# Deformable convolution and mixture of experts on one core: bands in two parts of 28 and 4, 128-row blocks, W1 and b2 copied by VectorE, W2 read in place

## The diff under test

1. The bands are split into a part of 28 and a part of 4. Each part has its own counts (`seen`, `seen2`), its own half of each expert's region, its own paddings and its own plan. Part one's plan is computed in the turns of bands 30 and 31, on 128 partitions, and turned onto one partition by PE.
2. Blocks have 128 rows: 63 for part one and 15 for part two, 78 in all, in place of 39 of 256. The first blocks stand between the routing steps of the last bands. The stage is written out without loops; `rows_in` and `y` have 16 slots, the other buffers 6.
3. The DMA that copied the weights is gone. VectorE copies W1, b1 and b2 (386 words a partition) from `w_all` to `w_blk` five blocks ahead; W2 is read by PE from `w_all` at an address held in a register. DVE and PE read the experts of the blocks packed eight to a word and unpack them with register instructions.
4. `keep_dest` is gone: the send takes the destinations from `rows_in`.
5. Groups 0 to 6 of the results are loaded back when the 63 blocks of part one have been sent; the last group when all have. A group is one DMA with 2 KB pieces in place of two with 512 B pieces; x1 and the output have the matching layout.
6. The exponentials and shares of the gate move from before the blocks to blocks 10 to 18.

The core of the diff:

```diff
-BLOCK = 256
-SUBS = BLOCK // P
+BLOCK = P
+SPLIT = 28
+PART_BANDS = (SPLIT, BANDS - SPLIT)
...
+PART_BLOCKS = tuple((2 * P * n + EXPERTS * (BLOCK - 1)) // BLOCK for n in PART_BANDS)
...
-RING = 4
...
+RING = 6
+AHEAD = RING - 1
+ROWS = 16
...
+            def write_paddings(part):
+
+                sp.wait_ge(s.plan_step, part * PLAN_LINKS + 2)
                 _, rows = nc.values_load_multi_w_load_instructions(
+                    pad_row[0:1, part, :], engines=[mybir.EngineType.SP], min_val=0, max_val=IDLE_ROW)
+                for row in rows:
...
+            def load_rows(i, row):
+                slot, uses = i % ROWS, i // ROWS
+                at_least(sp, sent[slot], 16 * uses)
+                sp.dma_start(rows_in[:, slot, :], routed[bass.ds(row, BLOCK), :]).then_inc(rows_arrived[slot], 16)
...
+            write_paddings(0)
+            sp.wait_ge(s.idle_written, 16)
             sp.wait_ge(s.plan_ready, 1)
...
+            rows = first_rows(0, 0)
+            part_written(0)
+            for i in range(FIRST_BLOCKS):
+                if i > 0 and i % PACK == 0:
+                    rows = first_rows(0, i)
+                load_rows(i, rows[i % PACK])
+                if i == 26:
+                    write_paddings(1)
+            sp.wait_ge(s.plan_ready, 2)
+            part_written(1)
+            for j in range(PART_BLOCKS[1]):
...
+            all_sent(sp, FIRST_BLOCKS)
+            for g in range(FIRST_BACKS):
                 load_back(g)
...
+            for g in range(BACKS):
+                if g == FIRST_BACKS:
+                    all_sent(sp, BLOCKS)
+                sp.wait_ge(s.out_ready, g + 1)
+                sp.dma_start(out[:, g * GB:(g + 1) * GB, :], x1[:, g * GB:(g + 1) * GB, :]).then_inc(s.stored, 16)
...
+            def send(i):
+                slot = i % ROWS
+                pool.wait_ge(s.y_done, i + 1)
+                nc.gpsimd.indirect_dma_start(
+                    result, bass.IndirectOffsetOnAxis(rows_in[:, slot, C:C + 1].bitcast(U32), 0), y[:, slot, :],
+                    None, bounds_check=2 * P * BANDS - 1, oob_is_err=False
+                ).then_inc(sent[slot], 16)
...
                 scatter(BANDS - 2, 0, 2)
+                send(0)
                 scatter(BANDS - 1, 1, 3)
...
+            for g in range(BACKS):
+                if g == FIRST_BACKS:
+                    all_sent(act, BLOCKS)
+                    for h in range(FIRST_BACKS, BACKS):
+                        act.dma_start(y_back(h), result[0:2 * P * BANDS, :].rearrange(
+                            "(c p g b) d -> g p c (b d)", c=2, p=P, b=GB)[h]).then_inc(back_arrived[h], 16)
...
+            def copy_weights(i, expert):
+
+                slot = i % RING
+                at_least(dve, s.y_done, i - (RING - 1))
+                nc.vector.tensor_copy(w_blk[:, slot, :], w_all[:, expert, 0:W_KEPT]).then_inc(s.w_copied, 1)
+
+            def finish(i):
+                slot = i % RING
+                dve.wait_ge(s.y_psum2, i + 1)
+                at_least(dve, sent[i % ROWS], 16 * (i // ROWS))
...
+            for i in range(2, BLOCKS):
+                finish(i)
+                if i + AHEAD == FIRST_BLOCKS:
+                    experts_of += load_words(dve, DVE_KIND, 1, 0, SECOND_WORDS)
+                if i + AHEAD < BLOCKS:
+                    copy_weights(i + AHEAD, experts_of[i + AHEAD])
...
+            for g in range(BACKS):
+                combine(g)
...
+            def down(i, expert):
+                slot = i % RING
+                pe.wait_ge(s.h_ready, i * HALVES + HALVES)
+                for h in range(HALVES):
+                    last = nc.tensor.matmul(moe_bank[slot][:, 3 * BLOCK:4 * BLOCK], hid[:, slot, h, :],
+                                            w_all[:, expert, W_KEPT + h * C:W_KEPT + (h + 1) * C],
+                                            start=(h == 0), stop=(h == HALVES - 1))
+                last.then_inc(s.y_psum2, 1)
...
+            experts_of = load_words(pe, mybir.EngineType.PE, 0, 0, WORDS)[:FIRST_BLOCKS]
+            for i in range(3, BLOCKS):
+                if i == 12:
+                    turn_plan(1, BANDS)
+                if i == 40:
+                    experts_of += load_words(pe, mybir.EngineType.PE, 1, 0, SECOND_WORDS)
+                up(i)
+                if i + 2 < BLOCKS:
+                    transpose_rows(i + 2)
+                down(i - 1, experts_of[i - 1])
```

More of the change, by code:

```diff
@@ L847, in _ @@
[L847 to L857 removed]
+                evacuate_rows(0)
@@ L1122, in step @@
                         multiply(b, par, 2)
+                    if known and b == SPLIT + 3:
+                        for link in range(6, PLAN_LINKS):
+                            plan(0, link)
                     residual(b - 1, other, 0)
@@ L1134, in step @@
                     choose(b - 2, par, 5)
+                    if known and b == SPLIT + 2:
+                        for link in range(6):
+                            plan(0, link)
+                    if known and b == SPLIT + 3:
+                        plan(0, PLAN_LINKS)
+                        plan(0, PLAN_LINKS + 1)
                     normalise(b - 1, other, (q + 3) % QUEUED)
```

667 lines of the change are left out of this document (347 added, 320 removed).

## What the kernel has to compute

```
x = x + deformable_conv3x3(layernorm(x))      # offsets and mask from a plain 3x3 conv; 9 bilinear samples a pixel
t = layernorm(x)                              # 4096 tokens of 128
probs = softmax(t @ gate_w + gate_b)          # 8 experts
top 2 of 8; cw = their probabilities
out = x + sum over the chosen e of cw[e] * (gelu(t @ W1[e] + b1[e]) @ W2[e] + b2[e])     # 128 -> 256 -> 128
```

## Baseline

| | |
|---|---|
| median of 3 runs | 394.06 us |
| the profiled execution, its own time | 396.24 us |
| its span | 394.40 us |
| PE busy / weight loads | 307.0 / 261.2 us |
| DVE / ACT / POOL busy | 224.6 / 203.4 / 217.8 us |
| mean granted clock of TensorE | 0.913 |
| DMA traffic | 57.8 MB, 147 GB/s over the span |

### One profiled run, no edit

One profiled execution on the slowest core, in us unless ns is written; L12 is line 12 of the kernel. 1 busy time (PEld: TensorE's weight loads), 2 busy tenths in 40 slices (PEclk: granted clock), 3 DMA queues, 4 the chain that ended last, 5 costly groups with the idle time before them and its releaser, 6 DMA issues.

```text
span 394.4 us, 9789 instructions
## 1 busy us (share of the span) xinstructions
PE 307.0 (78%) x2395; PEld 261.2 (66%) x2395; DVE 224.6 (57%) x988; ACT 203.4 (52%) x526; POOL 217.8 (55%) x319
## 2 busy tenths in 40 slices
PE   0999599999999999999999984069889887885000
PEld 0365388888898888898888873048767676775000
DVE  2974347888888888888888775402122221222085
ACT  1254557667667766766766750324434443432053
POOL 5012232576776767777777545206777777777300
PEclk9999869999999999999999997559999999999555
DMA  8948822222222222222222100654768777771397
GB/s 212 272 131 239 318 75 85 84 97 101 88 97 93 97 89 91 96 93 91 92 92 96 53 28 28 167 168 156 231 202 252 222 229 237 234 227 63 94 316 229
DMA packets 50345, 57.83 MB, mean 147 GB/s; under 512 B 6892, under 2 KB 37999, under 8 KB 50320
## 3 DMA queue, kind: packets, MB, share of 16 engines
q1 hardware_dynamic: 43824, 48.12, 38.7%
q0 software_dynamic: 4544, 8.44, 6.6%
q10 hardware_dynamic: 1952, 0.99, 1.2%
HBM read 30.66 MB, written 14.97 MB: 116 GB/s over the span
## 4 chain that ended last, share of the span: by engine, by line
PE 51%; SPq 16%; issue 10%; ACT 8%; DMA 8%; POOL 2%; DVE 2%; ACTq 2%; POOLq 0%; DVEq 0%
PE bank L1367 18%; PE bank L1357 16%; ACT samp L765 7%; SPq L490 5%; PE bank L1272 5%; SPq L499 4%; SPq L505 3%; PE bank L1306 3%; DMA wide<-result 2%; DMA w_blk<-w_all 2%; POOL result L665 2%; PE bank L1284 2%; DMA result<-y,to 1%; PE bank L1478 1%; SPq L542 1%
## 5 line engine op out<-in xcount | busy, mean ns | idle before, releaser
L665 POOL DMA_INDIRECT result<-y,to x78 | 76.8, 985 | 41.9 <-DVE to L1215 23.0
L1367 PE MATMUL bank<-filt_sb,samp 128*128 128x128 f32 x576 | 77.0, 282 | 5.9 <-ACT samp L765 4.7
L1357 PE MATMUL bank<-S,xwin 100*128 100x144 f32 x512 | 79.8, 307 | 0.1
L604 POOL DMA_INDIRECT routed<-payload,slot x64 | 64.5, 1007 | 25.7 <-issue 15.0
L1367 PEld LDWEIGHTS bank<-filt_sb,samp 128*128 128x128 f32 x576 | 70.1, 194 | 11.2 <-ACT samp L765 9.8
L1357 PEld LDWEIGHTS bank<-S,xwin 100*128 100x128 f32 x512 | 69.4, 194 | 8.4 <-issue 7.3
L1223 DVE TENSOR_TENSOR y<-bank,w_blk 128x256 f32<-128x256 f32 x39 | 16.6, 425 | 79.9 <-PE bank L1487 76.8
L736 ACT ACTIVATE ysp<-bank 100x512 f32<-100x512 f32 (+1 forms) x96 | 46.7, 487 | 26.8 <-PE bank L1306 25.3
L932 DVE TENSOR_TENSOR S<-ysp,bank 100x512 f32<-100x512 f32 (+1 forms) x96 | 53.0, 553 | 9.8 <-ACT ysp L736 3.8
L765 ACT ACTIVATE samp<-bank 128x432 f32<-128x432 f32 (+1 forms) x96 | 47.2, 492 | 20.4 <-PE bank L1357 19.3
L1478 PE MATMUL bank<-rowsT,w_blk 128*128 128x256 f32 x156 | 45.0, 413 | 15.6 <-DMA w_blk<-w_all 13.7
(11 more groups left out here) (109 smaller groups left out, 433.8 us busy)
## 6 DMA issues: line engine op xcount, KB each, us to landing
w_blk<-w_all SPq DMA_DIRECT2D x39, 321.0 KB
xwin<-lines SPq DMA_DIRECT2D x64, 120.0 KB
xwin<-lines SPq DMA_DIRECT2D x32, 160.0 KB
rows_in<-routed SPq DMA_DIRECT2D x39, 129.0 KB, 2.6
wide<-result SPq DMA_DIRECT2D x16, 256.0 KB, 4.7
w_all<-in_experts SPq DMA_DIRECT2D x4, 642.0 KB, 7.5
out_tiles<-res SPq DMA_DIRECT2D x8, 256.0 KB, 4.6
wide<-in_x_rows SPq DMA_DIRECT2D x3, 512.0 KB, 9.2
```

Source lines behind the costliest of these rows:

```text
L604: nc.gpsimd.indirect_dma_start(routed, bass.IndirectOffsetOnAxis(slot[:, par, c2:c2 + 1], 0), payload[:, q, c2, :], None).then_inc((s.scat ...
L665: nc.gpsimd.indirect_dma_start(result, bass.IndirectOffsetOnAxis(to[:, slot, j:j + 1].bitcast(U32), 0), y[:, slot, j, :], None, bounds_che ...
L1357: last = nc.tensor.matmul(bank[5 + (par + g) % 2][:, i * TAPS * TT:(i + 1) * TAPS * TT], xwin[:, q, t, :], weights[:, t], start=True, stop ...
L1367: last = nc.tensor.matmul(bank[7][:, 0:C], samp[:, par, j, :], filt_sb[:, order[j], :], start=(j == 0), stop=(j == TAPS - 1))
```

## Forecast, written ahead of the run

POOL's 78 sends at 1.29 us each were taken as the bound. From a span of 394.4, 12.1 off the start and 15.1 off the tail gave 367.2, so 367 us, range 361 to 382.

## On the chip

Change in run time: -5.9%.

The changed kernel takes **370.96 us**, the median of four runs (369.93 to 371.80); the kernel before took 394.25 (393.71 to 394.98) on the same chip. The ratio is 0.9407, with a 95% interval of 0.9378 to 0.9436. The profiled execution of the changed kernel took 371.16, over a span of 369.3. The prediction was 367 with a range of 361 to 382, from a span of 367.2.

The account below looks back on a forecast made before the run.

Parts of the forecast that it names:

- the 1.1 of the sum: In the stream, PE's time per 128-row block, forecast at 1.1 us against POOL's 1.29 a send.
- hold-up: Behind the first blocks, PE and DVE reading packed experts and cold blocks at half clock: 2.5 us charged, bounds 0 and 6.
- the links: Part one's plan: 12 short DVE steps in bands 30 and 31, 0.2 us each, 2.3 put on the bands' path.
- the 2.3 + 4.7: Start of the sends: 2.3 us for the first rows to arrive, then 4.7 for block 0 at cold clock.
- the send of block 0 starts at 251.3, set by block 0: Start of the sends: rows arrive at 246.6, block 0 needs 4.7 us, so its send starts at 251.3.
- when the blocks are ahead of the sends: In the stream, ACT's exponentials and two table loads come once, behind block 12, with blocks ahead of the sends.
- SP's 9.7 us of paddings at block 26: In the stream, part two's paddings take SP 3.2 + 6.5 us; claimed hidden by its lead, otherwise up to 5 us.
- I take 0, since the copy has one source: In the stream, DVE's weight copy was claimed to lengthen a send by 0, within bounds 0 and 0.18 us.
- The row at 201.22: Profile row before the change: a scatter of 0.97 us, read as having a one-source DVE operation of 0.42 wholly inside it.
- The other row, 102.51: Profile row before the change: a scatter in the bands that took 1.11 us beside DVE operations with two SBUF sources.
- the 13.9 of the upper bound: In the stream, the most the copies might add to the sends, from the upper bound of 0.18 us a send.
- the copy shuts POOL out: Rival for the stream: each send pays a whole copy, 0.35 us or more, giving 394 to 410 us; chance 0.07.

Follow-up runs that it names:

- the second profile: The changed kernel itself, unedited, run again beside the other runs of a later group: 370.51 us (368.97 to 374.33).

## Afterwards

### Why the prediction was right or wrong

**Right: the bound and both gains.** POOL's 1.29 a send bounds the stream, and PE's block took 1.10 (median distance of two W1 starts from 285 to 334), the 1.1 of the sum. The tail lost 15.5 (forecast 15.1), the start 16.5 (forecast 14.6, less 2.5 for a hold-up). Undone one at a time, the early return cost 12.3 us of span and the split of the start 12.6. No rival's mechanism set the time as a whole.

**The start: sizes off, cancelling.** PE's last eight products of the bands start at 239.12 (L1428), before at 237.65 (L1367), so the bands end 1.5 later, where the links were put at 2.3. The paddings were out sooner, so rows were issued at 242.04, not 244.3. Block 0 took 249.14 - 242.04 = 7.1 with the landing, as the 2.3 + 4.7 had it (the terms listed for the 4.7 add up to 4.57). The step "the send of block 0 starts at 251.3, set by block 0" failed: POOL's late scatters of bands 29 and 30 set it, at 252.05. Send 1 came at 255.88 (255.2).

**The hold-up of 2.5 was not there.** After send 1, POOL had no gap for 17 us; the loads of packed experts did not show, and PE was back at full clock for most blocks from 249.8 (two, at 253.6 and 255.5, still took 1.06 for W1). A smaller form came later and from elsewhere: 0.86 us behind ScalarE's table loads. I had written that the exponentials come "when the blocks are ahead of the sends"; three were ready then, and in the second profile, with four, the same stall cost nothing, so the 0.86 is partly chance. That SP's 9.7 us of paddings at block 26 would hide came out for the sends (SP issued no rows for 8.2 us, 270.5 to 278.6), but by little: with the exponentials moved, they cost PE 4.99.

**The step that failed: "I take 0, since the copy has one source".** A copy with one source does hold a send, by up to 0.19 in the changed kernel (1.17 at 339.99). The row at 201.22 was read as an operation inside a send. It starts in the same hundredth as the scatter, and what counts is an operation that is already under way. The other row, 102.51 with its 1.11, had one, which stood in the same trace:

```profile
102.45 0.34 DVE L913 SCALAR_TENSOR_TENSOR tent<-dist 128x180 f32<-128x180 f32 x1
```

It has 0.28 left at 102.51, and the scatter is 0.13 longer than 0.98. So the trace of before already held a case of the rule. In size the copy cost 0.93 us in sum, near the 0 that I took and far from the 13.9 of the upper bound. That it is so small is in part luck of phase: most copies happened not to be under way at a send's start.

**What was missing: the sums.** In the tail I checked that the seven groups are summed before the last send, and not what their sums do to the sends beside them. That is 2.61 us, the largest miss in the span, and the same mechanism. The rival "the copy shuts POOL out" named this mechanism with the wrong occasion: each send would have had to start inside a copy.

**The sum.** With the 2.5 not charged, the prediction's last send would have ended at 354.2. It ended at 359.23: 0.7 start + 0.86 gaps + 0.93 copies + 2.61 sums = 5.1. The charge of 2.5 that never came thus paid for half of what was left out, and the span is nearer than its parts. The tail was 369.3 - 359.23 = 10.1, forecast 10.5. Span 369.3, forecast 367.2. The profiled execution's own time, 371.16, is 1.9 above its span, and so was that of before, 396.24 over 394.4. But before's profiled execution was 2.2 above the median of its runs, and I carried that over (median 0.3 below the span); the changed kernel's was 0.2 above its median. That made 2 us of the miss.

**The shared ports.** The prediction said that the rule of the Trainium skill, "SBUF — State Buffer" ("Who interferes with whom"), disagreed with a row. The runs side with the rule in the main: a send that starts during a copy from SBUF to SBUF waits for its rest. They depart from it in two places. It gives the first of the two the ports for its whole length; here a copy inside a send of 0.98 took its plain 0.36, unless it began in the 0.18 to 0.45 before its end. And the Trainium skill says, there, that an operation with two SBUF sources holds up a GpSimd instruction that reads SBUF, and infers that `tensor_tensor` leaves descriptor generation alone; here the 128x512 addition cost each of the last five sends 0.49.

### What to carry to other kernels

Beside a stream of indirect DMAs from POOL, look at which DVE instruction is under way at each one's start: a copy, or an operation with two SBUF sources, costs the rest of its length less some 0.13, so long instructions and equal periods are what hurts, and a source in PSUM frees it. When a stage is moved to lie beside another, price it not only by whether it ends in time, but by what it does to the instructions that it now lies beside. A lead between two engines is spent once: here ScalarE's table loads and SP's paddings draw on the same few finished blocks, so moving one of them away from the other is not enough. And look at the start's bounding engine too: a block that is ready earlier gains nothing while POOL still waits for the bands' last scatters.

### What was unexpected of the hardware

- A send (indirect DMA on POOL, 0.98) is sensitive to DVE only at its start, by the rest of the running instruction less 0.11 to 0.14, for a copy with one SBUF source and for sums with two; not to an addition with one source in PSUM (0.60 left, no cost), nor to a copy that began within 0.04 ahead of it. A copy that begins 0.18 to 0.45 before a send's end ends 0.19 behind it (0.53 for 0.36 at 299.07).
- Two periodic streams lock: sums at 1.77 a group and sends at 1.29 became sends at 1.77, for five in a row. The less is left of a sum at a send's start, the sooner the next send comes, so the lag of 0.08 repeats.
- After a wait of 2.66 us of PE for ScalarE its granted clock went from 1.00 to 0.59 for the next 4 us, and to 0.60 for as long where the wait was placed later; two blocks ran at 1.2 GHz for the most part (W1 products 0.88 and 1.06, and 1.02 and 1.06 for 0.61). In the second profile of the same kernel the same wait left it at 1.00.
